# An eight-core audio tower: products of the states written into PSUM, the lower solve further ahead, copies and last-norm pieces moved

## The chip, the cores and the metric

One Trainium2 chip, all 8 of its cores running one program. Each core has 8 of the 64 sequences (256 tokens of width 256) and computes its whole result alone; the cores do not talk. The metric is device time in microseconds of the slowest core. Engines are named as in the profile: PE (TensorE), DVE (VectorE), ACT (ScalarE), POOL (GpSimd), SP (SyncE, which issues the transfers here).

## What is computed

Five stages on h, tokens x 256, in fp32:

```python
h = relu(patches(x) @ W1 + b1) @ W2 + b2
h += delta_rule_attention(layernorm(h))   # 16 heads of 64, 32 steps per sequence
h += experts(layernorm(h))                # 8 experts, each token weighs the best 2
h += state_space(layernorm(h))            # 512 channels x 16 states
h += tanh(((layernorm(h) @ weight) @ aux1) @ aux2 + bias)

# inside the attention, for each step t:
o_t = q_t S + D (q_t . k_t) v_t
S   = a_t (S - b_t k_t (k_t S)) + b_t k_t v_t
# inside the state space, for each channel and each of 16 states n:
h_t[n] = exp(delta_t A[n]) * h_{t-1}[n] + (delta_t u_t) * B_t[n]
y_t    = sum_n h_t[n] * C_t[n] + u_t D
```

## The kernel before, in words

Tokens lie in two subsets of 128 (SUBS = 2). Channels are on the partitions, tokens along the free dimension, so a tile of the state space is 128 x 512: four blocks of channels, each with 128 tokens.

**The attention's solve.** The recurrence of 32 steps is turned into a triangular solve per sequence and head. It is split into a lower half (steps 0 to 15, `low_rows`) and an upper half (`g_rows`). DVE does both by substitution, one product (`solve_product`, L328) and one subtraction (`solve_subtract`, L336) per step; each waits for the one before it in its own half. `LEAD` (L320) says how many lower steps stand before the first upper one; after that the two halves alternate in the loop at L788. When the lower half is done, DVE transposes it (L807, `low_ready`), and when the upper is done, that too (L814, `table_ready`). PE uses them in this order: `attend_own` for both subsets (L473, the term of a token with itself, whose values ACT weighs at L606), `solve_low` for both (L464, values times the lower table, copied by ACT at L628), `attend` for both (L464 again). `of_tokens` issues 64 small products for one subset, 128 matmul records. ACT squares the outcome (L633).

**The state space beside the experts.** Every expert of every subset is a step: 16 steps (`STEPS`), s = 8 to 15 being the second subset's experts, e = s - 8. PE projects expert e+1 up (L981), then expert e down (L998); DVE multiplies gate and up (`dve_act`, L1089) between the two. The state space of the first subset begins in these steps. For each of its 16 states n, DVE multiplies delta u by a row of B (`dve_input`, L1438; "the product") and scans (`dve_state`, L1467; "the scan"), with factors that ACT computes (L1373, four instructions a state). POOL weighs the state with a row of C (L1535), and PE adds the weighed tiles up in a bank (L1220; "gather", two matmul records each). `STATES_BESIDE` gives 9 states (AFTER = 9) to steps e = 3 to 7, the order on DVE being product n+1, scan n. The other 7 states of the first subset and all 16 of the second (s = 9 to 31) follow behind the experts with another form, `dve_input_apart` (L1452): B's rows are spread by PE into PSUM (L1236) and the product is written into PSUM, banks 0 and 5 in turn. For `POOL_INPUTS` the product comes from POOL (L1520) and ACT copies it into the bank (`act_keep_input`, L1358). In the 9 states beside the experts the product lies in scratch, in the very buffer that the scan then overwrites. The rows of B and C come from a copy in DRAM (L1153, L1162); the first four of B from PE (L1246).

**Around it.** `ssm.pe_gates` (L1192, the second half of the input projection, into bank 6) stands at e = 3 for the first subset; ACT takes its tanh at e = 4 and DVE finishes the gate (L1414) at e = 5. After the last expert DVE adds the residual (L1096), then the norm of the second subset runs: mean (L118), centre (L124), square (L130), variance (L135), root (L142, L145), scale (L149), then projection (L1192), ACT's copies (L1308, L1311), DVE's taps (L1404). Beside the second subset's states run the output of the first (`dve_out` L1480, L1275, L1282) and its last layer (`last`: centre L1564, square L1569, variance L1576, root L1583, sum L1595, scale L1602, tanh L1609, add L1615). The order on each engine is written by hand; engines meet through semaphores alone. Each engine runs its instructions in order.

## Time and profile before

| | |
|---|---|
| median of 3 runs | 303.53 us (302.75 to 311.2) |
| the profiled execution | 306.07 us, its slowest core's span 304.2 us |
| spans of the 8 cores in it | 295.8 to 304.2 us; core 1, shown here, is the slowest, core 2 the fastest |
| mean granted clock | core 1 0.912, core 2 0.950 |
| busy | PE 259.0 us (85%), DVE 195.9 (64%), ACT 157.8 (52%), POOL 67.4 (22%) |
| a product written into PSUM (L1452, 16 of them) | 686 ns |
| a product written into scratch with its row in PSUM (L1438, 4) | 670 ns |
| weighing on POOL (L1535) | 1089 to 1150 ns |

The profile is of one core. Times are from the span's start. A row of a timeline has the start, the duration, engine, line, operation, operands and count, and in brackets how long the engine had been idle before it and which instruction ended that. A count over 1 means instructions that follow each other without a gap. The granted clock is the share of the full TensorE clock (2.4 GHz) that was granted; 0.50 is the lower level.

### The profile page before, as it was taken

How to read it: one execution, taken by the hardware profiler on the slowest of the kernel's cores; microseconds unless marked ns; L12 is line 12 of the kernel's file. 1: busy time of each engine (PE TensorE's matmuls, PEld its weight loads, DVE VectorE, ACT ScalarE, POOL GpSimd, SP SyncE). 2: the span in 40 equal slices, each digit the busy share in tenths (PEclk: the TensorE clock that was granted, in tenths of full speed). 3: DMA queues.
4: the chain of work that ended last, by engine and by line, in shares of the span. 5: the costliest groups of instructions: out<-in, count | busy, mean ns of one | idle time of the engine just before them, and what ended most of it. 6: DMA issues, size and time to landing. Idle time of an engine off the chain costs nothing.

```text
span 304.2 us, 5579 instructions; the slowest of 8 cores (295.8 to 304.2 us)
## 1 busy us (share of the span) xinstructions
PE 259.0 (85%) x2204; PEld 202.8 (67%) x2204; DVE 195.9 (64%) x388; ACT 157.8 (52%) x370; POOL 67.4 (22%) x70
## 2 busy tenths in 40 slices
PE   7887989966994776999999999999957989999593
PEld 5665766643783256897999998999946535753153
DVE  0023799999499924624427533759995888796942
ACT  1123586864418522635526131669851477979604
POOL 0010000000000000003503330253654424566710
PEclk9996899995596799999999999999976699999788
DMA  7999999200000000004910000035000003400000
GB/s 132 310 322 322 347 276 320 117 2 0 2 0 1 0 4 4 2 0 114 373 69 0 2 2 1 0 85 197 0 0 2 2 0 97 181 1 2 17 0 17
DMA packets 6875, 25.31 MB, mean 83 GB/s; under 512 B 881, under 2 KB 1713, under 8 KB 5954
## 3 DMA queue, kind: packets, MB, share of 16 engines
q1 hardware_dynamic: 6850, 24.96, 25.8%
q8 instruction: 17, 0.28, 0.4%
q14 instruction: 8, 0.07, 0.1%
HBM read 24.66 MB, written 0.29 MB: 82 GB/s over the span
## 4 chain that ended last, share of the span: by engine, by line
PE 31%; DVE 7%; issue 7%; POOL 4%; DMA 2%; ACT 2%; SPq 0%; ACTq 0%; POOLq 0%; DVEq 0%
PE ps_layers L998 8%; PE ps_layers L981 8%; PE ps_layers L1220 3%; POOL scratch L1535 3%; PE ps_layers L966 3%; PE ps_layers L1192 2%; DMA w_down_early<-b_c 2%; DVE scratch L1404 2%; PE ps_layers L950 1%; DVE scratch L1438 1%; DVE scratch L1467 1%; PE ps_layers L1236 1%; PE ps_layers L118 1%; PE ps_layers L1200 1%; PE ps_layers L135 1%
## 5 line engine op out<-in xcount | busy, mean ns | idle before, releaser
L1373 ACT ACTIVATE scratch<-scratch 128x124 f32<-128x124 f32 x128 | 38.3, 387 | 5.7 <-DVE scratch L1467 4.1
L1220 PE MATMUL ps_layers<-scratch,const 128*128 128x512 f32 x64 | 35.0, 676 | 4.5 <-POOL scratch L1535 4.4
L657 DVE SCALAR_TENSOR_TENSOR scratch<-scratch,vec 128x256 f32<-128x256 f32 x72 | 29.6, 480 | 1.9 <-ACT scratch L540 1.9
L1106 POOL TENSOR_TENSOR scratch<-scratch 128x512 f32<-128x512 f32 x16 | 20.9, 1330 | 42.0 <-DVE scratch L1080 38.6
L1467 DVE TENSOR_TENSOR_SCAN scratch<-scratch,ps_layers 128x512 f32<-128x512 f32 x23 | 26.9, 1205 | 3.5 <-ACT ps_layers L1358 3.4
L1505 POOL MEMSET scratch<- 128x48 f32 x1 | 0.1, 145 | 120.1 <-POOLq L276 120.1
L1535 POOL TENSOR_TENSOR scratch<-scratch,w_up_early 128x512 f32<-128x512 f32 x16 | 18.4, 1150 | 31.7 <-DVE scratch L1467 29.5
L1220 PEld LDWEIGHTS ps_layers<-scratch,const 128*128 128x128 f32 x64 | 12.2, 209 | 19.7 <-POOL scratch L1535 11.0
L382 PE MATMUL ps_layers<-scratch 128*128 128x256 f32 x96 | 25.2, 420 | 0.0
L998 PE MATMUL ps_layers<-scratch 128*128 128x128 f32 x128 | 18.3, 304 | 5.0 <-DVE scratch L1089 5.0
L382 PEld LDWEIGHTS ps_layers<-scratch 128*128 128x128 f32 x96 | 19.9, 212 | 3.9 <-issue 0.5
L998 PEld LDWEIGHTS ps_layers<-scratch 128*128 128x128 f32 x128 | 17.1, 216 | 5.6 <-DVE scratch L1089 5.6
L1535 POOL TENSOR_TENSOR scratch<-scratch,w_down_early 128x512 f32<-128x512 f32 x15 | 16.3, 1089 | 9.6 <-DVE scratch L1467 9.6
L392 PE MATMUL ps_layers<-scratch,const 128*128 128x512 f32 x16 | 10.4, 737 | 8.4 <-DVE scratch L669 7.0
L1080 DVE SCALAR_TENSOR_TENSOR scratch<-scratch,ps_layers 128x512 f32<-128x512 f32 x16 | 10.2, 679 | 10.9 <-ACT scratch L1031 10.9
L981 PE MATMUL ps_layers<-scratch,w_up_early 128*128 128x128 f32 x128 | 16.3, 278 | 0.0
L998 PE MATMUL ps_layers<-scratch,w_down_early 128*128 128x128 f32 x128 | 15.9, 276 | 0.0
L981 PE MATMUL ps_layers<-scratch 128*128 128x128 f32 x128 | 15.7, 276 | 0.0
L981 PEld LDWEIGHTS ps_layers<-scratch,w_up_early 128*128 128x128 f32 x128 | 15.1, 192 | 0.5 <-issue 0.2
L1467 DVE TENSOR_TENSOR_SCAN scratch<-scratch 128x512 f32<-128x512 f32 x9 | 15.4, 1709 | 0.0
L998 PEld LDWEIGHTS ps_layers<-scratch,w_down_early 128*128 128x128 f32 x128 | 15.0, 192 | 0.1
L981 PEld LDWEIGHTS ps_layers<-scratch 128*128 128x128 f32 x128 | 14.9, 192 | 0.1
(223 smaller groups left out, 516.4 us busy)
## 6 DMA issues: line engine op xcount, KB each, us to landing
scratch<-in_Wkqv SPq DMA_DIRECT2D x1, 3072.0 KB, 19.3
scratch<-in_x_and_W SPq DMA_DIRECT2D x4, 512.0 KB, 8.1
w_up_early<-in_W_up SPq DMA_DIRECT2D x4, 512.0 KB, 21.3
w_down_early<-in_W_down SPq DMA_DIRECT2D x4, 512.0 KB, 23.5
scratch<-in_W_up SPq DMA_DIRECT2D x4, 512.0 KB, 8.7
scratch<-in_W_down SPq DMA_DIRECT2D x4, 512.0 KB, 9.6
scratch<-in_Wg SPq DMA_DIRECT2D x1, 1024.0 KB, 21.6
scratch<-in_Wo SPq DMA_DIRECT2D x1, 1024.0 KB, 24.6
```

What stands on the lines that cost most here:

```text
L382: mm = pe.matmul(proj_banks(n)[:, kind * N:(kind + 1) * N], mem.w_kqv[:, kind, k, n * P:(n + 1) * P], xn[:, k, :], start=(k == 0), stop=(k ...
L392: pe.matmul(ps[:, TURN_BANK, :], cst["turn"], acted[n % 2][:, 0:2].rearrange("p a b -> p (a b)"), start=True, stop=True).then_inc(shuffled, 1)
L657: dve.scalar_tensor_tensor(own, padded[n % 2][:, kind * SEQ:(kind + 1) * SEQ, j:j + L], tap_weight(kind, n, j), own, ALU.mult, ALU.add).th ...
L966: mm = pe.matmul(self.ps[:, self.GATE[e], m * P:(m + 1) * P], self.mem.w_b[h, pair, m * P:(m + 1) * P], self.ghid[i][h, pair, :], start=Tr ...
L981: mm = pe.matmul(self.ps[:, self.UP[e % 2], m * P:(m + 1) * P], w_up[:, k, m * P:(m + 1) * P], self.norm.xn[i][:, k, :], start=(k == 0), s ...
L998: mm = pe.matmul(self.ps[:, self.DOWN, c * P:(c + 1) * P], w_down[:, m, c * P:(c + 1) * P], self.acts[e % 2][:, m, :], start=(e == 0 and m ...
L1080: dve.scalar_tensor_tensor(gated, gated, 1.0, self.ps[:, self.GATE[e % 2], :], ALU.add, ALU.mult).then_inc(self.gate_read, 1)
L1106: pool.tensor_tensor(self.gated[s % GATED], self.gated[s % GATED], self.shares_sb[i][:, e:e + 1].broadcast_to([P, FC, P]), ALU.mult).then_ ...
L1220: pe.matmul(self.ps[:, self.SUMS, :], self.mem.cst["ident"], self.weighed[(i * STATES + n) % Y_BUFFERS].rearrange("p a b -> p (a b)"), sta ...
L1373: a = act.activation(out[:, c, :, 1:L], self.delta[i].rearrange("p c (q l) -> p c q l", l=L)[:, c, :, 1:L], ACT.Exp, scale=self.neg_a[:, w ...
L1467: dve.tensor_tensor_scan(state, self.factor[s % FACTORS].rearrange("p a b -> p (a b)"), given, 0.0, ALU.mult, ALU.add).then_inc(self.state ...
L1535: return engine.tensor_tensor(self.weighed[s % Y_BUFFERS], self.state[s % STATE_BUFFERS], self.rows[i][:, n // 2, 1, n % 2:n % 2 + 1, :].b ...
```

## The change

Five edits:

- `LEAD` goes from 6 to 10: four more pairs of lower steps come before the first upper step, each waiting for its predecessor.
- PE runs the own terms of subset 0, both subsets' lower products, then the own terms of subset 1.
- The products of the 9 states beside the experts are written into PSUM: banks 7 and 6 in turn for n = 0 to 3, 7 and 4 for n = 4 to 8. A product of n >= 2 waits until the scan of n-2, which read the same bank, is done (`state_ready` at n-1). The scan reads it from there. The waits for the buffers of the states move from the product to the scan. The gates' projection, tanh and gate move by two experts (3, 4, 5 to 5, 6, 7), since bank 6 is in use; PE's later users of banks 4, 6 and 7 wait for the states.
- State 11 is no longer among `POOL_INPUTS`; ACT's copies for the second subset stand directly behind the factors of their own state (before, behind those of three states later), and one gather moves from before to behind the second norm's variance.
- Pieces of the first subset's last layer move to later states; PE's gates of the second subset move behind the output product.

```diff
-        LEAD = 6
+        LEAD = 10
...
-            for s in range(SUBS):
-                attend_own(s)
-            pe.wait_ge(loads.whole, 1)
-            pe.wait_ge(q_kept, 1)
+            attend_own(0)
             for s in range(SUBS):
                 solve_low(s)
+            attend_own(1)
             for s in range(SUBS):
                 attend(s)
...
             low_product_of(5)
+            for k in range(5, LEAD - 1):
+                low_subtract_of(k)
+                low_product_of(k + 1)
...
     def pe_mean(self, pe, i):
         if i:
             pe.wait_ge(self.delta_ready, i)
+            pe.wait_ge(self.state_ready, AFTER)
...
     def pe_gates(self, pe, i):
         if i:
             pe.wait_ge(self.gate_ready, i)
+        else:
+            pe.wait_ge(self.state_ready, self.GROUP)
...
         if n == 0 and i == 0:
-            pe.wait_ge(self.input_ready, self.GROUP)
+            pe.wait_ge(self.state_ready, AFTER)
...
-        if s >= STATE_BUFFERS:
-            dve.wait_ge(self.weighed_ready, s - STATE_BUFFERS + 1)
+        if n == self.GROUP + 1:
+            dve.wait_ge(self.input_ready, self.GROUP)
+        if n >= 2:
+            dve.wait_ge(self.state_ready, n - 1)
...
-        dve.tensor_tensor(self.state[s % STATE_BUFFERS], self.delta_u[i], row.broadcast_to([P, IC, P]),
-                          ALU.mult).then_inc(self.input_ready, 1)
+        dve.tensor_tensor(self.input_bank(s).rearrange("p (c t) -> p c t", c=IC), self.delta_u[i],
+                          row.broadcast_to([P, IC, P]), ALU.mult).then_inc(self.input_ready, 1)
 
     def input_bank(self, s):
-        return self.ps[:, self.INPUTS[s % 2], :]
+
+        if s >= AFTER:
+            banks = self.INPUTS
+        elif s < self.GROUP:
+            banks = self.SMALL, self.GATES
+        else:
+            banks = self.SMALL, self.SUMS
+        return self.ps[:, banks[s % 2], :]
...
-        given = state
-        if s >= AFTER:
-            given = self.input_bank(s)
+        if s >= STATE_BUFFERS:
             dve.wait_ge(self.weighed_ready, s - STATE_BUFFERS + 1)
...
-                if e == 3:
+                if e == 5:
                     ssm.pe_gates(pe, 0)
...
-            gather(0, 1)
             ssm.norm.variance(pe, 1)
-            gather(1, 2)
+            gather(0, 2)
             ssm.pe_inputs(pe, 1)
...
-            ssm.pe_gates(pe, 1)
             ssm.pe_free_out(pe, 0)
             ssm.pe_out(pe)
+            ssm.pe_gates(pe, 1)
...
+                if n == STATES + 7:
                     last.pe_variance(pe, 0)
-                if n == STATES + 6:
-                    last.pe_sum(pe, 0)
                 if n == STATES + 8:
                     ssm.pe_spread_b(pe, FIRST_GROUP + 5)
+                if n == STATES + 9:
+                    last.pe_sum(pe, 0)
...
-                    if e == 4:
+                    if e == 6:
                         ssm.act_tanh_gate(act, 0)
...
-            ssm.act_keep_input(act, POOL_INPUTS[0])
             ssm.act_factors(act, 0, FACTORS_AFTER)
...
-            ssm.act_keep_input(act, POOL_INPUTS[1])
+            ssm.act_keep_input(act, POOL_INPUTS[0])
...
                 ssm.act_factors(act, 1, n)
-                if n >= 3 and STATES + n - 3 in POOL_INPUTS:
-                    ssm.act_keep_input(act, STATES + n - 3)
+                if STATES + n in POOL_INPUTS:
+                    ssm.act_keep_input(act, STATES + n)
...
-                if n == 11:
+                if n == 12:
                     last.act_tanh(act, 0)
                     ssm.act_tanh_gate(act, 1)
-            ssm.act_keep_input(act, POOL_INPUTS[-1])
...
-                    if e == 5:
+                    if e == 7:
                         ssm.dve_gate(dve, 0)
...
-                if n == STATES + 4:
+                if n == STATES + 6:
                     last.dve_centre(dve, 0)
                     ssm.dve_residual(dve)
-                if n == STATES + 8:
+                if n == STATES + 11:
                     last.dve_scale(dve, 0)
-                if n == STATES + 12:
+                if n == STATES + 14:
+                    ssm.dve_gate(dve, 1)
+                if n == STATES + 15:
                     last.dve_add(dve, 0)
-                if n == STATES + 13:
-                    ssm.dve_gate(dve, 1)
...
-POOL_INPUTS = (AFTER + 2, AFTER + 4, *(STATES + n for n in (2, 4, 8, 10, 14)))
-POOL_INPUT_AT = (AFTER, AFTER + 1, *(max(STATES, s - 3) for s in POOL_INPUTS[2:]))
+POOL_INPUTS = (AFTER + 4, *(STATES + n for n in (2, 4, 8, 10, 14)))
+POOL_INPUT_AT = (AFTER + 1, *(max(STATES, s - 3) for s in POOL_INPUTS[1:]))
```

## Rows read from the trace of the kernel before

**Rows 1.** The page's costliest groups, then the scan's line alone (ns min/median/max, first and last start).

```profile
L1467 DVE TENSOR_TENSOR_SCAN scratch<-scratch,ps_layers 128x512 f32<-128x512 f32 x23 | 26.9, 1205 | 3.5 <-ACT ps_layers L1358 3.4
...
L1467 DVE TENSOR_TENSOR_SCAN scratch<-scratch 128x512 f32<-128x512 f32 x9 | 15.4, 1709 | 0.0
...
L1467 DVE TENSOR_TENSOR_SCAN scratch<-scratch x9: 1209/1750/2294, 207.0 to 229.3; 128x512 f32<-128x512 f32 x9
```

**Rows 2.** Timeline of DVE, core 1, beside the experts and behind them.

```profile
213.22 1.22 DVE L1438 TENSOR_TENSOR scratch<-scratch,w_up_early 128x512 f32<-128x512 f32 x1
...
220.69 0.66 DVE L1438 TENSOR_TENSOR scratch<-scratch,w_up_early 128x512 f32<-128x512 f32 x1
221.27 2.10 DVE L1467 TENSOR_TENSOR_SCAN scratch<-scratch 128x512 f32<-128x512 f32 x1
...
232.51 0.42 DVE L1096 TENSOR_TENSOR hT<-hT,ps_layers 128x256 f32<-128x256 f32 x1 [1.43 <-PE ps_layers L998]
...
244.69 1.23 DVE L1404 SCALAR_TENSOR_TENSOR scratch<-scratch,vec 128x128 f32<-128x128 f32 x1 [0.17 <-ACT scratch L1311]
```

**Rows 3.** Timeline of POOL in the same stretch.

```profile
220.84 1.45 POOL L1535 TENSOR_TENSOR scratch<-scratch,w_up_early 128x512 f32<-128x512 f32 x1 [1.16 <-DVE scratch L1467]
```

**Rows 4.** Timeline of PE in the same stretch.

```profile
209.66 2.05 PE L1192 MATMUL ps_layers<-scratch,w_in 128*128 128x128 f32 x16
...
224.01 3.44 PE L998 MATMUL ps_layers<-scratch 128*128 128x128 f32 x16 [2.77 <-DVE scratch L1089]
229.47 3.01 PE L998 MATMUL ps_layers<-scratch 128*128 128x128 f32 x16 [2.03 <-DVE scratch L1089]
...
236.57 2.08 PE L1220 MATMUL ps_layers<-scratch,const 128*128 128x512 f32 x2
```

**Rows 5.** Windows of core 1: length, busy us of each engine, granted clock, DMA share, GB/s.

```profile
223.00:228.00 5.00, 3.44 (x16) 3.25 (x16) 5.00 (x6) 2.99 (x9) 2.54 (x2) 0.66 0.00 0
...
233.00:238.00 5.00, 5.00 (x16) 3.96 (x17) 3.02 (x5) 0.42 (x1) 0.31 (x1) 0.50 0.01 3
```

**Rows 6.** Timeline of DVE on core 2: the residual, and the first taps.

```profile
227.86 0.42 DVE L1096 TENSOR_TENSOR hT<-hT,ps_layers 128x256 f32<-128x256 f32 x1 [1.73 <-PE ps_layers L998]
...
236.84 3.30 DVE L1404 SCALAR_TENSOR_TENSOR scratch<-scratch,vec 128x128 f32<-128x128 f32 x6
```

**Rows 7.** Timeline of PE, core 1, in the attention.

```profile
99.09 2.66 PE L473 MATMUL ps_layers<-scratch,const 128*128 128x512 f32 x4
103.89 3.59 PE L473 MATMUL ps_layers<-scratch,const 128*128 128x512 f32 x4 [2.14 <-ACT scratch L606]
107.41 2.65 PE L464 MATMUL ps_layers<-scratch 32*32 32x64 f32 x170
...
114.96 2.01 PE L464 MATMUL ps_layers<-scratch 32*32 32x64 f32 x128 [1.89 <-issue]
```

**Rows 8.** Timeline of DVE, core 1, in the attention's solve.

```profile
95.51 0.21 DVE L328 TENSOR_TENSOR scratch<-scratch 128x50 f32<-128x50 f32 x1
95.64 0.27 DVE L336 TENSOR_TENSOR scratch<-scratch 128x108 f32<-128x108 f32 x1
...
102.20 1.04 DVE L807 STREAM_TRANSPOSE scratch<-scratch 128x512 f32<-128x512 f32 x1
...
106.58 0.42 DVE L811 TENSOR_TENSOR scratch<-scratch 128x256 f32<-128x256 f32 x1
107.03 1.06 DVE L814 STREAM_TRANSPOSE scratch<-scratch 128x512 f32<-128x512 f32 x1
```

**Rows 9.** Waits from 232 to the end: who for whom, us in total, times, longest.

```profile
DVE scratch L1467 <- ACT ps_layers L1358: 3.4, 2, 1.9
...
DVE scratch L1480 <- PE ps_layers L1220: 2.7, 1, 2.7
...
DVE scratch L1602 <- PE ps_layers L1595: 0.9, 1, 0.9
```

**Rows 10.** Timeline of ACT, core 1, at the start of the last stage.

```profile
257.13 7.04 ACT L1373 ACTIVATE scratch<-scratch 128x124 f32<-128x124 f32 x24 [0.76 <-DVE scratch L1419]
```

More of the change, by code:

```diff
@@ L1462, in dve_state @@
         state = self.state[s % STATE_BUFFERS].rearrange("p a b -> p (a b)")
-        given = state
-        if s >= AFTER:
-            given = self.input_bank(s)
+        if s >= STATE_BUFFERS:
             dve.wait_ge(self.weighed_ready, s - STATE_BUFFERS + 1)
-        dve.tensor_tensor_scan(state, self.factor[s % FACTORS].rearrange("p a b -> p (a b)"), given, 0.0, ALU.mult,
+        dve.tensor_tensor_scan(state, self.factor[s % FACTORS].rearrange("p a b -> p (a b)"), self.input_bank(s), 0.0, ALU.mult,
                                ALU.add).then_inc(self.state_ready, 1)
```

## The prediction

> **What bounds the kernel now.** The page comes first: PE is busy 85% of the span and DVE 64%, yet neither bounds it throughout. The groups [rows 1] then show one instruction at two prices: the scan of a state takes 1205 ns where its input lies in PSUM (23 times) and 1709 ns where both inputs lie in scratch (9 times, all beside the experts); these nine range from 1209 to 2294 ns. The timelines of DVE, POOL and PE explain the spread. POOL weighs a state beside every second DVE instruction. A scan that meets it takes up to 2.3 us (2.10 at 221.27), a product with both inputs in scratch 1.22 instead of 0.66 [rows 2], and POOL's own 1.09 becomes 1.45 when DVE came first [rows 3]. The PSUM scans are never held: 1205 is their mean with POOL beside them. Meanwhile PE waits for DVE before the down products of the last two experts, 2.77 and 2.03 us [rows 4], and DVE is busy for 5.00 of 5.00 us in the window 223 to 228 [rows 5]. So this stage is bound by DVE, and part of it is DVE waiting for POOL.
>
> The same windows show the aftermath: the granted clock falls to 0.66 and then to 0.50, the lower level (1.2 GHz), after PE has waited. Core 2 is the comparison, since its clock was higher at this place: from the residual to the first tap it needs 227.86 to 236.84, 9.0 us [rows 6]; core 1, the slowest, needs 232.51 to 244.69, 12.2 us [rows 2].
>
> In the attention, PE runs the own terms of subset 1 from 103.89 and starts the lower products only at 107.41 [rows 7], though their table was written at 102.20 + 1.04 = 103.24 [rows 8]. In the last stage DVE waits 3.4 us, in two waits, for ScalarE's copy of an input, and 2.7 us for PE's last gather [rows 9].
>
> **Part a, the attention.** Four pairs of lower steps move ahead of the upper solve. Nothing is added, but a step that alternates with the other solve costs DVE little: the lower product at 95.51 occupies 0.13 us before the next starts; an instruction that waits for its predecessor costs its duration and 0.03 more (106.58 to 107.03) [rows 8]. Eight lower steps of some 0.22 alone are 8 x 0.25 = 2.0 us instead of 8 x 0.13 = 1.0. The upper table, ready at 107.03 + 1.06 = 108.09, comes near 109.1. The lower table is spared the four upper pairs that stood before it, about 3.1 us, and pays the 1.0: 101.1. PE finishes the own term of subset 0 at 99.09 + 2.66 = 101.75, so the lower products start there, 5.7 us earlier. The own term of subset 1 (2.66 to 3.59 us) follows them and ends at 109.1 to 110.4, and the upper products need the table of 109.1. Those of subset 0 ended near 116.3 (of the 128 matmuls from 114.96, 87 were theirs), after a gap of 1.89 marked issue [rows 7]. Without a gap 128 matmuls take 2.01: end at 111.3, 5 us earlier; with gaps as before 3.3 earlier. Bounds 1 and 5; I take **3.3**, since the gaps follow the number of instructions, which stays.
>
> **Part b, products into PSUM.** Nine scans at 1.205 instead of 15.4 in sum: 15.4 - 10.8 = 4.6 us [rows 1]. One of them stands behind the last expert's product, so about 4.1 lie before it. Against this: a product now waits for the scan just before it. At four places (n = 2, 3, 6, 8) no expert's work lies between; the overlap of 0.08 that 220.69 + 0.66 and 221.27 show goes, and 0.03 comes: 4 x 0.1 = 0.4. The products of n = 6 and 8 start as POOL starts on the same scan; losing to it costs 1.22 - 0.66 = 0.56 each [rows 2], so 0 to 1.1; I take 0.5. The gate's 0.6 leaves the way of the last expert's product. Sum to that product: 4.1 - 0.4 - 0.5 + 0.6 = **3.8** (2.7 to 4.3). Writing a product into PSUM costs nothing new, as the 16 of the later stage show in the table above. PE's gate projection, 2.05 us at 209.66 [rows 4], moves to where PE waited; its own wait, for states 0 to 3, is over by then. PE's blocks from 204.9 on, about ten of sixteen matmuls at 1.9, end near 224 if nothing stops them, before DVE's new end, so PE does not take over.
>
> What a scan from PSUM costs, rows decide: 1205 ns against 1209 for the one in scratch that met nobody [rows 1]. The Trainium skill says otherwise (VectorE: DVE Perf Modes, the section on the TRN2 errata): its table gives a Vector instruction 58 fixed cycles with an SBUF source and 120 with a PSUM source. By that, an estimate, the nine scans would pay 9 x 62 cycles at 0.96 GHz, 0.6 us, and the sum below would be 13.3 instead of 13.9; the rows do not show this difference.
>
> **Part c, the clock behind it.** PE waits less before the last two down products (about 3 us in place of 4.8, with the gates in between). Where the clock then stays, the last one takes 2.05, as the sixteen matmuls at 209.66 do, instead of 3.01, and the stretch to the first tap is core 2's 9.0 plus 0.6 for the product that DVE takes over from POOL and ScalarE: 9.6 against 12.2. Together 1.0 + 2.6 = 3.6. Where the clock falls, there remains the gather (2.08 us at 236.57, at half clock [rows 4]), which moves behind the variance, less the product: 1.4. The slowest of eight cores counts and I cannot exclude a fall on one, so I take the middle, **2.5** (0.5 to 3.6; a loss is not among the bounds, since PE only gets busier). ScalarE is freed of a copy and POOL of a product; neither was on the path. The write and reads of b_c through SP keep their order and shift along.
>
> **Part d, the last stage.** The copy for state 18 stood behind six sets of factors, 257.13 to 264.17 [rows 10]; now it stands behind three, at about 260.8, when POOL has just staged it (POOL's queue is unchanged there). The two waits of 3.4 us go, and the one of 0.9 before the last norm's scaling too [rows 9], as that moves back three states. New: with a copy due at state s, ScalarE waits for state s-2 and has 0.6 + 1.2 until the factors of s+1 are there, while DVE does a product and a scan, 1.9: just even. Behind the factors of state 28 now lie a table load, tanh and tanh gate, 2.6 us, and I work out 1.0 us of DVE waiting before state 29. DVE gains 3.4 + 0.9 - 1.0 = 3.3. Then the gathers: they ran late at half clock, so DVE waited 2.7 [rows 9], where one at full clock takes about 1.1; the new ones come 2 us apart and keep up: 0.3 to 1.6 more, take 1.0. Against it, a PE that is less busy may carry the lower clock into the closing products, up to 2.5. I take **4.3** (1.0 to 5.5).
>
> Sum: 3.3 + 3.8 + 2.5 + 4.3 = 13.9 us. The profiled execution took 306.07 us (span 304.2 and 1.9 around it), which gives 292.2; it lies 2.5 above the median 303.53 of the three runs, and from that the forecast is 303.53 - 13.9 = **289.6 us**. Its own range: 286 to 294.
>
> **Rivals.** (1) The clock falls all the same. For it: [rows 5] show it on core 1, and PE still has waits of 1 to 2 us. Part c gives 1.4, part d loses 2.5: 3.3 + 3.8 + 1.4 + 1.8 = 10.3, so 293.2 us. Against: core 2 was spared at the same waits.
> (2) The waits only move on. POOL, released by the same scan as the next product, gets in first and holds DVE at n = 5 to 8, 4 x 0.56 = 2.2, so part b gives 2.1; part c 0.5; in the last stage new waits for copies and factors leave 1.0; attention 1.5. Sum 5.1, so 298.4 us. For it: the product at 213.22 took 1.22. Against: at 220.69 DVE was first [rows 2] and POOL paid [rows 3]. The Trainium skill (SBUF — State Buffer, the section on its two separate sides) has it as a lock: whichever of a Vector instruction with two SBUF inputs and a GpSimd instruction starts first holds the shared pair throughout, and the other stops. The rows agree with it.
> (3) Slower: ScalarE's lead in the last stage is lost. Place: the factors behind the copies. Price: if each of 16 sets is computed only after a scan releases it, 16 x 1.2 = 19.2 [rows 10], with part d's 4.3 gone: 303.5 - 9.6 + 19.2 = 313.1 us. It decides once ScalarE's work per state exceeds DVE's. Against: 16 sets at 1.17, five copies and about 4 us of the rest are near 26 us; DVE has about 28.
>
> **How the numbers follow.** Forecast 0.58, rival 1 0.20, rival 2 0.14, rival 3 0.04, better than 284 in 0.04. About 2%, 6 us, is what a measurement of this kernel can tell from no change; so faster (below 297.4) 0.58 + 0.20 + 0.04 = 0.82, within it 0.14, slower 0.04. The range 284 to 297 leaves out rivals 2 and 3 and the best case: about 0.2.
>
> **What would show it.** Part a: the lower table at 101, the first lower product right behind the own term, ScalarE's squares 3 to 5 us earlier. Part b: nine scans of 1.2 us; products of n = 6 and 8 at 0.7 (mine) or 1.2 (rival 2). Part c: a granted clock near 1 between the residual and the taps, 9.6 us long. Part d: no DVE wait ended by ScalarE's copy, one of 1 us before state 29. The forecast is wrong if DVE rests beside the experts, if factors end DVE's waits in the last stage again and again, or if the closing products run at half clock.

## The result, and the profile after

The changed kernel takes 0.9644 of the time of the one before, with an interval of 0.9589 to 0.9698. On the 303.53 us of before that is 292.7 us, 10.8 less; the forecast was 289.6, 13.9 less. In some executions of every kernel two or more cores ran at a lower granted clock (a mean of about 0.86 instead of 0.94) and took some 10 us longer; ratios and totals leave these executions out, so that of the changed kernel those of 292.26 and 292.42 us count, and of c_best11, the last kernel below, none does. The profiled execution took 292.42 us, its slowest core's span is 290.6.

Stage by stage, as the median of the eight cores of each profiled execution, in us:

| stage | before | after | gain | forecast |
|---|---|---|---|---|
| a: transpose of the first upper rows (L785, after L783) to ScalarE's second square in the attention | 26.75 | 22.68 | 4.1 | 3.3 |
| from there to the first subset's delta (L1419, after L1423) | 84.37 | 84.37 | 0 | 0 |
| b: from there to the end of the last expert's product (L1089, after L1090) | 25.14 | 22.70 | 2.4 | 3.8 |
| c: from there to the first tap of the second subset (L1404, after L1408) | 15.1 | 13.8 | 1.3 | 2.5 |
| first tap to the first output (L1480, after L1491) | 16.66 | 16.66 | 0 | 0 |
| d: first output to the second | 32.5 | 28.94 | 3.6 | 4.3 |
| closing | 9.89 | 9.88 | 0 | (within d) |

In c the core decides: before 12.4 to 16.1, after 12.2 to 14.6. The medians' gains sum to 11.4, and the median of the eight spans fell by 11.6, from 299.8 to 288.2. The latest cores, core 1 of before and core 6 of after, gain only 0.7 in c (15.3 to 14.6). Put in for the 1.3 this would make the sum 10.8, just what the ratio gives; but that would be luck and no confirmation, since the same two cores gain 5.75 in a and 4.0 in d.

**The page.** The scan's groups, two of 1205 and 1709 ns in [rows 1], are now one. The first row is the granted clock in 40 slices of 7.3 us:

```profile
PEclk9999999996569799999999999999997599999999
...
L1478 DVE TENSOR_TENSOR_SCAN scratch<-scratch,ps_layers 128x512 f32<-128x512 f32 x32 | 38.0, 1207 | 2.3 <-ACT ps_layers L1362 1.4
```

All 32 scans cost 1207 ns, and ScalarE's copies end 1.4 us of the waits before them instead of 3.4. The clock still falls in the two slices from 218 to 232 (7 and 5).

**Beside the experts.** The timeline of DVE on core 6, to be laid beside [rows 2]; L1444 writes a product, L1478 scans:

```profile
210.08 1.26 DVE L1444 TENSOR_TENSOR ps_layers<-scratch,w_up_early 128x512 f32<-128x512 f32 x1
...
212.50 0.70 DVE L1444 TENSOR_TENSOR ps_layers<-scratch,w_up_early 128x512 f32<-128x512 f32 x1
...
215.96 1.21 DVE L1478 TENSOR_TENSOR_SCAN scratch<-scratch,ps_layers 128x512 f32<-128x512 f32 x1
217.28 1.62 DVE L1444 TENSOR_TENSOR ps_layers<-scratch,w_up_early 128x512 f32<-128x512 f32 x1
218.81 1.21 DVE L1478 TENSOR_TENSOR_SCAN scratch<-scratch,ps_layers 128x512 f32<-128x512 f32 x1
```

And POOL, which here multiplies shares of an expert (L1107) and weighs states (L1546), with [rows 3]:

```profile
209.51 2.96 POOL L1107 TENSOR_TENSOR scratch<-scratch 128x512 f32<-128x512 f32 x2
212.54 1.60 POOL L1546 TENSOR_TENSOR scratch<-scratch,w_up_early 128x512 f32<-128x512 f32 x1
...
217.25 1.09 POOL L1546 TENSOR_TENSOR scratch<-scratch,w_up_early 128x512 f32<-128x512 f32 x1 [1.76 <-DVE scratch L1478]
```

The scans are never held, but the products are. The one of state 6 starts 0.04 before POOL (212.50 against 212.54), takes 0.70, and POOL pays with 1.60 instead of 1.09. The one of state 8 starts 0.03 after POOL (217.28 against 217.25): POOL takes its 1.09, and the product 1.62. State 5's, at 210.08, now meets POOL's shares and takes 1.26.

**Behind the experts.** The timeline of PE, beside [rows 4], and the windows of the same core (columns as in [rows 5]):

```profile
220.65 2.90 PE L999 MATMUL ps_layers<-scratch 128*128 128x128 f32 x16 [3.03 <-DVE scratch L1090]
224.06 1.22 PE L118 MATMUL ps_layers<-hT,const 128*128 128x128 f32 x4 [0.51 <-DVE hT L1097]
225.21 2.93 PE L1240 MATMUL ps_layers<-scratch,const 32*128 32x128 f32 x12
228.06 1.22 PE L135 MATMUL ps_layers<-scratch,const 128*128 128x128 f32 x4
229.08 3.28 PE L1224 MATMUL ps_layers<-scratch,const 128*128 128x512 f32 x4
```

```profile
221.00:228.00 7.00, 6.49 (x32) 5.80 (x30) 3.27 (x6) 0.42 (x1) 1.28 (x2) 0.55 0.01 2
228.00:233.00 5.00, 5.00 (x17) 3.15 (x17) 5.00 (x8) 3.23 (x7) 1.84 (x2) 0.61 0.01 3
```

The two waits of 2.77 and 2.03 have become one, of 3.03. Behind it the granted clock is 0.55 and 0.61, so mostly the lower level (1.2 GHz).

**The attention.** PE again, beside [rows 7]:

```profile
97.64 2.45 PE L473 MATMUL ps_layers<-scratch,const 128*128 128x512 f32 x4
100.34 2.65 PE L464 MATMUL ps_layers<-scratch 32*32 32x64 f32 x175 [0.25 <-DVE scratch L808]
104.41 1.35 PE L464 MATMUL ps_layers<-scratch 32*32 32x64 f32 x81 [1.42 <-issue]
105.69 1.99 PE L473 MATMUL ps_layers<-scratch,const 128*128 128x512 f32 x4
108.32 2.67 PE L464 MATMUL ps_layers<-scratch 32*32 32x64 f32 x170 [0.64 <-DVE scratch L815]
111.85 1.44 PE L464 MATMUL ps_layers<-scratch 32*32 32x64 f32 x86 [0.85 <-issue]
```

The lower products (L464) follow the first own term (L473) after 0.25, the second own term stands between them and the upper ones, and there are two gaps marked issue.

**The last stage.** DVE's waits there, beside [rows 9], and the ScalarE row behind the first:

```profile
265.42 0.37 ACT L1594 ACTIVATE scratch<-ps_layers,const 128x128 f32<-128x128 f32 x1 [2.02 <-PE ps_layers L1587]
...
267.80 1.22 DVE L1478 TENSOR_TENSOR_SCAN scratch<-scratch,ps_layers 128x512 f32<-128x512 f32 x1 [1.41 <-ACT ps_layers L1362]
...
273.85 1.22 DVE L1478 TENSOR_TENSOR_SCAN scratch<-scratch,ps_layers 128x512 f32<-128x512 f32 x1 [0.83 <-issue]
...
280.76 0.88 DVE L1491 SCALAR_TENSOR_TENSOR scratch<-ps_layers,scratch 128x128 f32<-128x128 f32 x4 [1.22 <-PE ps_layers L1224]
```

Three waits of 1.41, 0.83 and 1.22 stand where two for copies (3.4 in all), 0.9 and 2.7 stood. The closing products are not slower: 9.88 us against 9.89.

### The profile page after: what moved, and what is told of

It reads as the page before. It is cut to its first block, busy times and chain, and to the rows that moved or that the text cites. A ratio compares the mean times of both kernels' runs of the same rounds, so it can differ in the third digit from the quotient of the medians.

```text
span 290.6 us, 5581 instructions; the slowest of 8 cores (285.3 to 290.6 us)
## 1 busy us (share of the span) xinstructions
PE 253.0 (87%) x2206; PEld 200.4 (69%) x2206; DVE 193.5 (67%) x389; ACT 157.1 (54%) x369; POOL 65.9 (23%) x69
## 4 chain that ended last, share of the span: by engine, by line
PE 35%; DVE 10%; ACT 7%; issue 2%; ACTq 0%; DVEq 0%
PE ps_layers L999 7%; PE ps_layers L982 7%; PE ps_layers L1224 6%; DVE scratch L1478 3%; ACT scratch L1377 2%; PE ps_layers L967 2%; PE ps_layers L1196 2%; DVE ps_layers L1444 2%; PE ps_layers L1240 2%; DVE scratch L1408 2%; PE ps_layers L951 1%; PE ps_layers L1279 1%; PE ps_layers L135 1%; PE ps_layers L1264 1%; PE ps_layers L1211 1%
## 5 line engine op out<-in xcount | busy, mean ns | idle before, releaser
L1478 DVE TENSOR_TENSOR_SCAN scratch<-scratch,ps_layers 128x512 f32<-128x512 f32 x32 | 38.0, 1207 | 2.3 <-ACT ps_layers L1362 1.4
L1224 PE MATMUL ps_layers<-scratch,const 128*128 128x512 f32 x64 | 32.0, 629 | 3.0 <-POOL scratch L1546 3.0
L1107 POOL TENSOR_TENSOR scratch<-scratch 128x512 f32<-128x512 f32 x16 | 20.9, 1330 | 42.0 <-DVE scratch L1081 38.6
L1546 POOL TENSOR_TENSOR scratch<-scratch,w_up_early 128x512 f32<-128x512 f32 x16 | 18.0, 1127 | 30.0 <-DVE scratch L1478 21.4
L1224 PEld LDWEIGHTS ps_layers<-scratch,const 128*128 128x128 f32 x64 | 11.5, 198 | 17.2 <-issue 8.9
L382 PE MATMUL ps_layers<-scratch 128*128 128x256 f32 x96 | 22.5, 385 | 0.7 <-ACT scratch L538 0.7
L382 PEld LDWEIGHTS ps_layers<-scratch 128*128 128x128 f32 x96 | 17.7, 189 | 4.2 <-ACT scratch L538 1.1
L999 PE MATMUL ps_layers<-scratch 128*128 128x128 f32 x128 | 16.7, 287 | 4.1 <-DVE scratch L1090 4.1
L999 PEld LDWEIGHTS ps_layers<-scratch 128*128 128x128 f32 x128 | 15.7, 200 | 4.6 <-DVE scratch L1090 4.6
L1546 POOL TENSOR_TENSOR scratch<-scratch,w_down_early 128x512 f32<-128x512 f32 x15 | 16.4, 1098 | 8.2 <-DVE scratch L1478 8.2
L392 PE MATMUL ps_layers<-scratch,const 128*128 128x512 f32 x16 | 10.7, 756 | 8.4 <-DVE scratch L667 6.7
L982 PE MATMUL ps_layers<-scratch 128*128 128x128 f32 x128 | 15.8, 277 | 0.0
L982 PEld LDWEIGHTS ps_layers<-scratch,w_up_early 128*128 128x128 f32 x128 | 15.1, 192 | 0.5 <-issue 0.2
L982 PEld LDWEIGHTS ps_layers<-scratch 128*128 128x128 f32 x128 | 14.9, 192 | 0.2
L1090 DVE TENSOR_TENSOR scratch<-scratch,ps_layers 128x512 f32<-128x512 f32 x16 | 10.9, 678 | 6.3 <-POOL scratch L1107 3.3
```

What stands on the lines that cost most here:

```text
L382: mm = pe.matmul(proj_banks(n)[:, kind * N:(kind + 1) * N], mem.w_kqv[:, kind, k, n * P:(n + 1) * P], xn[:, k, :], start=(k == 0), stop=(k ...
L392: pe.matmul(ps[:, TURN_BANK, :], cst["turn"], acted[n % 2][:, 0:2].rearrange("p a b -> p (a b)"), start=True, stop=True).then_inc(shuffled, 1)
L982: mm = pe.matmul(self.ps[:, self.UP[e % 2], m * P:(m + 1) * P], w_up[:, k, m * P:(m + 1) * P], self.norm.xn[i][:, k, :], start=(k == 0), s ...
L999: mm = pe.matmul(self.ps[:, self.DOWN, c * P:(c + 1) * P], w_down[:, m, c * P:(c + 1) * P], self.acts[e % 2][:, m, :], start=(e == 0 and m ...
L1090: dve.tensor_tensor(self.acts[s % 2].rearrange("p a b -> p (a b)"), self.gated[s % GATED].rearrange("p a b -> p (a b)"), self.ps[:, self.U ...
L1107: pool.tensor_tensor(self.gated[s % GATED], self.gated[s % GATED], self.shares_sb[i][:, e:e + 1].broadcast_to([P, FC, P]), ALU.mult).then_ ...
```

## The experiments

Twelve kernels ran. The stages of each are read from one profiled execution, core by core; the last two were also timed in five rounds.

### The attention: order alone, lead alone

The kernel before with only the order of PE's work changed (b_order):

```diff
-            for s in range(SUBS):
-                attend_own(s)
-            pe.wait_ge(loads.whole, 1)
-            pe.wait_ge(q_kept, 1)
+            attend_own(0)
             for s in range(SUBS):
                 solve_low(s)
+            attend_own(1)
```

> The kernel before with one edit: PE runs subset 1's own terms behind both lower products. Lower solve still 6 steps ahead. Read on every core: from the start of the solve's first table (the transpose of the upper half's first rows) to ScalarE's second square, 26.3 to 28.1 us before, 22.4 to 23.3 in the changed kernel. Theory A (the order is what gained): PE can start the lower products when the lower table is there, 11.5 us after the transpose, instead of 13.7 to 15.6; the second square comes 1.8 to 3 us earlier, and the 10-step lead is worth the remaining 1 to 2. Theory B (order and lead are worth nothing apart): under 1 us, since the lower table at 11.5 is nearly as late as the old start.

Measured, on cores 0 to 3: the second square comes at 24.07 to 25.05 us, median 24.3, instead of 26.75; the lower table stays at 11.48. So the order alone gives about 2.5.

The kernel before with only LEAD = 10 and its four pairs of steps (b_lead):

```diff
-        LEAD = 6
+        LEAD = 10
...
             low_product_of(5)
+            for k in range(5, LEAD - 1):
+                low_subtract_of(k)
+                low_product_of(k + 1)
```

> The kernel before with one edit: 10 lower steps ahead instead of 6; PE's order as before. Theory A: the lower table ends 9.25 us after the transpose instead of 11.47 and the upper one 17.3 instead of 16.3, but PE stands in subset 1's own terms until 13.7 or later, so the second square moves by less than 0.5 us. Theory B (the early table itself gains): 1.5 us or more.

Measured: lower table 9.24 instead of 11.48, upper table 17.33 instead of 16.34, second square 26.70 instead of 26.75 at the median (25.7 to 27.9 over the cores): nothing. PE on core 1 of b_order, the rows with gaps of its core 2, and core 1 of b_lead:

```profile
101.96 4.13 PE L464 MATMUL ps_layers<-scratch 32*32 32x64 f32 x175 [2.49 <-DVE scratch L805]
106.45 1.35 PE L464 MATMUL ps_layers<-scratch 32*32 32x64 f32 x81 [0.35 <-issue]
107.73 1.99 PE L473 MATMUL ps_layers<-scratch,const 128*128 128x512 f32 x4
```

```profile
102.58 1.35 PE L464 MATMUL ps_layers<-scratch 32*32 32x64 f32 x81 [1.43 <-issue]
...
109.47 1.44 PE L464 MATMUL ps_layers<-scratch 32*32 32x64 f32 x86 [1.01 <-issue]
```

```profile
101.48 1.96 PE L473 MATMUL ps_layers<-scratch,const 128*128 128x512 f32 x4 [2.87 <-ACT scratch L606]
103.37 2.64 PE L464 MATMUL ps_layers<-scratch 32*32 32x64 f32 x170
107.22 1.99 PE L464 MATMUL ps_layers<-scratch 32*32 32x64 f32 x127 [1.22 <-issue]
111.10 2.01 PE L464 MATMUL ps_layers<-scratch 32*32 32x64 f32 x128 [1.89 <-issue]
114.83 1.45 PE L464 MATMUL ps_layers<-scratch 32*32 32x64 f32 x87 [1.72 <-issue]
```

With the order alone, PE waits 2.49 for the lower table and then, on this core, runs the products mostly at the lower clock (4.13 for 175, where 170 take 2.65). Core 0 does so too; cores 2 and 3 wait as long (2.65 and 2.62) and keep the upper level (2.65 for 175), and are 0.2 to 1.0 earlier at the second square. With the lead alone the table is early, but PE is still waiting for the second own term's input, 2.87. And all 512 small products stand in one row, with three gaps of 4.8 us together. Each edit removes one of two waits at the same place; together, in the changed kernel, they give 4.1, more than the sum of the two.

### Products into PSUM alone

The kernel before with the edit of part b, its waits and the moved gate, and nothing else (b_psum):

```diff
-        dve.tensor_tensor(self.state[s % STATE_BUFFERS], self.delta_u[i], row.broadcast_to([P, IC, P]),
+        dve.tensor_tensor(self.input_bank(s).rearrange("p (c t) -> p c t", c=IC), self.delta_u[i],
...
-                if e == 3:
+                if e == 5:
                     ssm.pe_gates(pe, 0)
```

> The kernel before with the 9 products beside the experts in PSUM, the waits this needs and the gates' projection, tanh and gate two experts later; all else as before. From the delta to the end of the last expert's product: 25.14 us before, 22.70 in the changed kernel, on all cores. Theory A (the whole of it is this edit): 22.7, scans all near 1.21 us, the product of state 8 near 1.6 beside POOL. From the residual to the first tap: 12.2 or 9.0 as before, depending on the clock. Theory B (the other edits help): over 23.5.

Measured: 22.70 to the last expert's product on all cores, the very number of the changed kernel, so b is this edit's. But from the residual to the first tap all eight cores take 8.93, where the changed kernel has 9.6 to 11.7. The wait is as long (3.0), but the fall of the clock is over sooner (PE, core 1):

```profile
223.28 3.67 PE L998 MATMUL ps_layers<-scratch 128*128 128x128 f32 x16 [3.02 <-DVE scratch L1089]
227.46 0.71 PE L118 MATMUL ps_layers<-hT,const 128*128 128x128 f32 x4 [0.51 <-DVE hT L1096]
...
230.82 1.02 PE L1223 MATMUL ps_layers<-scratch,const 128*128 128x512 f32 x2
```

The down product pays 3.67, and the mean behind it is already at the upper level again (0.71 against 1.22); on cores 0 and 3 not even the down product pays (2.14 from the last expert's product to the residual). From the last expert's product to the first tap, this kernel takes 12.6 at the median, 1.2 less than the changed one.

### The third load of rows, waited for one product earlier

On the changed kernel (a_rowwait). State 8's product carried one wait more than state 6's, for its rows; here that wait sits at the product before:

```diff
-        if n >= self.GROUP and n in ROW_PIECES:
-            dve.wait_ge(self.rows_in[i * ROW_LOADS + ROW_PIECES.index(n)], 16)
+        if n >= self.GROUP and n + 1 in ROW_PIECES:
+            dve.wait_ge(self.rows_in[i * ROW_LOADS + ROW_PIECES.index(n + 1)], 16)
+        if n == self.GROUP:
+            dve.wait_ge(self.rows_in[i * ROW_LOADS + ROW_PIECES.index(n)], 16)
```

> The changed kernel with one edit: DVE's wait for the third transfer of B's rows stands one product earlier, so the product of state 8 waits for the scan alone. In the changed kernel it starts 0.11 us behind the scan, POOL 0.08 behind it, and it takes 1.62 us; the product of state 6 starts 0.03 behind its scan and takes 0.70. Theory A (a race for the shared pair, lost by one more wait): it starts 0.04 behind and takes 0.7, POOL's weighing then about 1.6; from the delta to the last expert's product 21.8 instead of 22.7. Theory B (state 8 loses for another reason, as the rows' transfer or POOL's queue): still 1.2 to 1.6, and 22.7.

Measured: 21.71 instead of 22.70 on every core. DVE and POOL on core 2:

```profile
214.82 0.70 DVE L1446 TENSOR_TENSOR ps_layers<-scratch,w_up_early 128x512 f32<-128x512 f32 x1
...
214.87 1.60 POOL L1548 TENSOR_TENSOR scratch<-scratch,w_up_early 128x512 f32<-128x512 f32 x1 [1.75 <-DVE scratch L1480]
```

The scan before ends at 214.79 (213.58 + 1.21). POOL starts 0.08 behind it, as it did in the changed kernel (217.17 and 217.25). The product starts 0.03 behind it instead of 0.11, and now POOL pays. So one wait instruction, worth some 0.08 us, cost 0.99 us. The Trainium skill (SBUF — State Buffer, SBUF: two separate sides) puts it as an exclusive lock that whichever of the two starts first holds for its whole instruction; this run agrees, 0.05 us being enough to decide it.

The edit did more than that. PE's wait before the last down product is 2.04 instead of 3.03, and the stretch from the last expert's product to the first tap takes 12.2 at the median instead of 13.8; on three cores it is still 14.6.

### Idle products ahead of the last down product

On the changed kernel (a_warm), ten records of idle products, 2.32 us, in PE's wait:

```diff
+                if e == EXPERTS - 1:
+                    mem.keep_warm(pe, ps[:, moe.UP[0], 0:IDLE], 5)
                 moe.pe_down(pe, 1, e, 0)
```

> The changed kernel with ten idle matmul records (2.3 us at full clock) of 256 columns in PE's wait of 3.0 us before the last down product, in a bank that nobody reads. Theory A (the clock falls because PE rests there): granted clock near 1 from the residual to the taps on all cores, that stretch 10.1 us everywhere instead of 11.5 on five of eight, down product 2.05 instead of 2.9. Theory B (the fall has other causes, as work before it or the chip as a whole): half of the cores still at 11.5.

Measured: from the last expert's product to the residual 2.14, to the tap 9.31, on all eight cores, 11.45 together instead of 12.2 to 14.6. PE on core 7:

```profile
216.71 2.32 PE L83 MATMUL ps_layers<-idle 128*128 128x256 f32 x10
219.91 2.05 PE L999 MATMUL ps_layers<-scratch 128*128 128x128 f32 x16 [0.87 <-DVE scratch L1090]
...
225.19 1.88 PE L1224 MATMUL ps_layers<-scratch,const 128*128 128x512 f32 x4
```

The wait is 0.87, the down product costs 2.05 instead of the 2.90 of core 6 above, the two gathers 1.88 instead of 3.28. Only idle work was added, and the same instructions take less time, so this gain, 2.4 us at the median, is the clock. On four cores (2, 4, 5 and 7) the last stage came out 0.4 to 1.1 longer (29.3 to 30.0): there DVE waits 1.6 to 2.2 for the last gather instead of 1.2, and on core 2 the granted clock from 270 to 275 is 0.72, though PE had no wait of 1 us in that stage. Two cores of a_rowwait (0 and 2) had the same, with a last stage of 29.93.

### The gathers behind the projection

On the changed kernel (a_gather):

```diff
-            gather(0, 2)
             ssm.pe_inputs(pe, 1)
-            gather(2, AFTER)
+            gather(0, AFTER)
```

> The changed kernel with both gathers of states 0 and 1 behind the second projection instead of before it. From the residual to the first tap: 11.5 to 11.65 us on the cores at half clock, 10.0 to 10.2 on the others. Theory A (PE reaches the projection late because of the gathers, 3.3 us for four records at half clock): about 1.5 us less on slow cores, 10.1, and 0.5 to 1 less on the others. Theory B (DVE's two products and scans bound it): under 0.5 less; or POOL, now waiting longer for the gathers, holds the taps.

Measured: residual to tap 10.8 to 12.0, no better; tap to output 19.2 to 23.9 instead of 16.4 to 16.7. Core 7, DVE and then POOL:

```profile
234.23 7.44 DVE L1408 SCALAR_TENSOR_TENSOR scratch<-scratch,vec 128x128 f32<-128x128 f32 x12 [1.42 <-ACT scratch L1315]
...
250.60 0.69 DVE L1423 SCALAR_TENSOR_TENSOR scratch<-ps_layers,scratch 128x512 f32<-128x512 f32 x1 [2.85 <-ACT scratch L1355]
...
234.46 1.09 POOL L1546 TENSOR_TENSOR scratch<-scratch,w_up_early 128x512 f32<-128x512 f32 x1 [12.53 <-PE ps_layers L1224]
```

The gathers free the buffers in which POOL puts its weighed states. Without them POOL stood 12.5 us and then worked through its arrears during the taps: twelve taps took 7.44 instead of 4.96. Later DVE waits 2.85 for delta, where the changed kernel has 0.7. On this core PE waited before the projection and the granted clock was 0.50 from 225 to 230 and 0.65 from 230 to 235; that this is why delta came late was not tried by itself. Two gathers of 1 to 2 us ahead of the projection are the cheaper place.

### State 11's product back on GpSimd

On the changed kernel, with state 11's copy and product on ScalarE and GpSimd and one gather on either side of the variance, as before (a_pool11):

```diff
-            ssm.norm.variance(pe, 1)
-            gather(0, 2)
+            gather(0, 1)
+            ssm.norm.variance(pe, 1)
+            gather(1, 2)
...
-POOL_INPUTS = (AFTER + 4, *(STATES + n for n in (2, 4, 8, 10, 14)))
+POOL_INPUTS = (AFTER + 2, AFTER + 4, *(STATES + n for n in (2, 4, 8, 10, 14)))
```

> The changed kernel with state 11's copy and product given back to ScalarE and GpSimd, and one gather of each pair on either side of the variance, as in the kernel before. Theory A (the three microseconds of TensorE's silence ahead of the last down product set the clock of what follows, and on how many cores the second projection then runs slow is decided by the gathers' place beside it): from the residual to the first tap 8.9 to 9.7 instead of 9.6 to 11.7, since with the products in PSUM and this order all cores had 8.93. Theory B (these places cost nothing and the six early spreads, or luck of the clock, made the difference): unchanged, 9.6 to 11.7. Both: the taps to the output within 0.5 of 16.5 if GpSimd's extra product is hidden there, up to 1.5 more if it holds the shared pair.

Measured: four cores take 8.93 from residual to tap, four 12.2. Both theories had missed that: the order has two outcomes and not one. With the order of before, 2 of 8 cores were quick in the profile before, 5 in b_order, 5 in b_lead, 8 in b_psum, 5 in b_copies and 4 here, while the order of the change gives values between, 9.3 to 11.9 in five kernels (the changed one, a_rowwait, a_warm, a_var and a_gates). So it trades the two for the middle, and no run shows it to gain: from the last expert's product to the first tap the medians are 13.9 here, 12.6 in b_psum and 13.8 in the changed kernel. What decides between 8.93 and 12.2 on a core was not found.

### The last stage: copies alone, the gate, the variance

The kernel before with only ScalarE's copies moved right behind their own factors (b_copies):

```diff
-                if n >= 3 and STATES + n - 3 in POOL_INPUTS:
-                    ssm.act_keep_input(act, STATES + n - 3)
+                if STATES + n in POOL_INPUTS:
+                    ssm.act_keep_input(act, STATES + n)
```

> The kernel before with one edit: ScalarE's copies for the second subset stand directly behind the factors of their own state. From the first output product of DVE to the second: 31.6 to 33.0 us before, 28.94 in the changed kernel. Theory A (the copies gained it): 2.5 to 3.5 us less, DVE no longer waits for a copy. Theory B (the moved pieces of the last norm gained it): under 1.5 us less, and new waits of DVE for factors or for the norm's pieces take the copies' place.

Measured: first output to second 31.56 to 31.61 on all cores, against 31.64 to 33.05 of before. Waits of core 0 in this stage (who for whom, total, times, longest):

```profile
DVE scratch L1602 <- PE ps_layers L1595: 2.4, 1, 2.4
DVE scratch L1564 <- PE ps_layers L1282: 1.7, 1, 1.7
...
DVE scratch L1467 <- ACT ps_layers L1358: 0.8, 1, 0.8
```

The waits for copies fall from 3.4 to 0.8, but DVE is now at the last norm's pieces earlier than their input: 2.4 for the sum (0.9 before) and 1.7 for the output product (0.7 before). The copies were worth only 0.1 to 1.5 while the pieces stood where they stood; both together give 3.6.

The changed kernel with the gate products ahead of the first output again (a_gates):

```diff
-            ssm.pe_free_out(pe, 0)
-            ssm.pe_out(pe)
-            ssm.pe_gates(pe, 1)
+            ssm.pe_gates(pe, 1)
+            ssm.pe_free_out(pe, 0)
+            ssm.pe_out(pe)
```

> The changed kernel with the second subset's gate products of TensorE ahead of the first output's freeing and product again, as in the kernel before; the pieces of the last norm stay where the change puts them. It tells what of the last stage's gain is this one swap. Theory A (the pieces and the copies made the gain): from the first output to the second 28.9 to 29.5 instead of 28.94, the output's product some 1 to 2 us later and hidden. Theory B (the swap let the output's residual come in time for the centre, before the swap a wait of 1.7): 30.3 to 31.

Measured: 28.9 to 29.0 on six of eight cores, 29.92 and 29.05 on cores 3 and 7, two of the four whose mean granted clock was only 0.85 to 0.87. This swap is worth nothing; what gains are the copies and the pieces.

The changed kernel with the last norm's variance two gathers earlier on PE (a_var):

```diff
-                if n == STATES + 7:
+                if n == STATES + 5:
                     last.pe_variance(pe, 0)
```

> The changed kernel with PE's variance of subset 0's last norm two gathers earlier. In the changed kernel ScalarE waits 2.0 us for it, its next factors and the copy for state 26 come late and DVE waits 1.4 us for that copy. Theory A: ScalarE's wait falls under 0.5, DVE's wait goes, from first to second output product 27.6 instead of 28.94. Theory B (DVE only meets the next late thing, the factors of state 29 or POOL's weighing): 28.5 or more.

Measured: 28.00 on six cores and 28.54 on two, instead of 28.94. ScalarE's 2.02 falls to 0.31 and DVE's 1.41 is gone. In its place DVE waits 1.65 for the sum (core 1), which the edit left where it was:

```profile
269.36 0.42 DVE L1613 TENSOR_TENSOR scratch<-ps_layers,scratch 128x256 f32<-128x256 f32 x1 [1.65 <-PE ps_layers L1606]
```

### What the experiments add up to

a_rowwait, a_warm and a_var together, and the sum one gather earlier too (c_best):

```diff
-                if n == STATES + 9:
+                if n == STATES + 8:
                     last.pe_sum(pe, 0)
```

> The changed kernel with the three edits that gained when run alone (the third rows' wait one product earlier; ten records of idle products ahead of the last down product; the last norm's variance two gathers earlier) and the norm's sum one gather earlier as well. If the gains add: to the last expert's product 21.7 instead of 22.7, from there to the first tap 11.5 instead of 13.8, first output to second 28.0 less the 0.9 that the wait for the sum still took, about 27.2; together about 5.0 us, so some 287.5 us, and 0.948 of the kernel before. If the clock's saving is already in the others or the row wait moves the phase of the clock: 288.5 to 290.

Measured: 0.9434 of the kernel before (0.9348 to 0.9519), from only two executions of each, 286.82 and 287.58 us beside 303.94 and 304.94; this comparison is on record as unclear. The interval lies below the changed kernel's too, and the stages say the same. They are 21.70, then 11.45 at the median, and 27.22: 1.0, 2.4 and 1.7 less than the changed kernel, 5.1 in sum, and 292.3 less 287.2 is 5.1. The window that had 0.55 on core 6:

```profile
221.00:228.00 7.00, 5.89 (x35) 4.35 (x36) 5.76 (x10) 3.64 (x8) 3.17 (x4) 1.00 0.01 5
```

On cores 3 and 4 the same stretch takes 12.0 and 12.2. PE of core 3, with its longest wait from 196 on, and the gathers in which the clock fell:

```profile
206.19 2.05 PE L999 MATMUL ps_layers<-scratch 128*128 128x128 f32 x16 [0.84 <-DVE scratch L1090]
...
224.96 3.46 PE L1224 MATMUL ps_layers<-scratch,const 128*128 128x512 f32 x4
```

The granted clock there is 1.00 up to 225 and 0.52 from 225 to 228.5. So the clock can fall here with no long wait ahead of it; why it did on two cores is open.

The same with state 11's product back on GpSimd, as in a_pool11 (c_best11):

> The same as the combination, with state 11's copy and product back on ScalarE and GpSimd and the gathers on either side of the variance as in the kernel before. If only the clock made the difference between 8.9 and 12.2 in this order, and the idle products keep it up: residual to first tap 8.9 instead of 9.3 on all cores, total 0.4 shorter than the combination's. If not: 12.2 on some cores again and up to 3 us longer.

Measured: residual to tap 8.94 on all eight cores, tap to output 16.58 instead of 16.43, so 0.2 less in sum. With the idle products ahead of it, the order of before does not show its second outcome of 12.2 on any core of this execution. The ratio on record, 0.9797 (0.9676 to 0.9918), can't be read against c_best's, as no execution counts. Cores 0, 1, 6 and 7 of the profiled one span 280.6 to 283.4 us, cores 2 to 7 of c_best's 280.5 to 285.2.

## Why the prediction was right, and where it was not

The sign and the rough size were right: 10.8 us gained of 13.9 forecast, inside the range. By its own steps:

**Part a, 3.3 forecast, 4.1 measured.** The lower table moved by -2.24 (forecast 103.24 to 101.1, -2.1) and the upper by +0.99 (+1.0), so the price of a step alone against one that alternates was right. The lower products came right behind the own term (0.25), the squares within the forecast 3 to 5 us. The term that was off is the gaps, which "follow the number of instructions, which stays". They were three, 4.35 us on core 1 (1.02, 1.89 and 1.44), and are two, 2.27 on core 6, with four long products between the halves. The two that [rows 7] does not show:

```profile
111.08 1.99 PE L464 MATMUL ps_layers<-scratch 32*32 32x64 f32 x127 [1.02 <-issue]
...
118.42 1.45 PE L464 MATMUL ps_layers<-scratch 32*32 32x64 f32 x87 [1.44 <-issue]
```

That this was an effect of order, cores 2 and 3 of b_order show, at the upper clock: 2.44 and 2.56 in two gaps, where b_lead still has three on every core. That the four long products give the instructions behind them time to come in is a guess; no run separates it.

**Part b, 3.8 forecast, 2.4 measured.** Laid out by the distance from one start to the next on DVE: the eight scans ahead of the last expert's product 13.05 before (core 1) and 9.58 after (core 6), so 3.5, where 4.1 - 0.4 = 3.7 was forecast; the gate 0.6, as forecast; the nine products 6.38 before and 8.02 after, a loss of 1.6 where 0.5 was taken and 1.1 was the bound. This is the step that failed, and it puts the part below its own bound of 2.7. It was asked of states 6 and 8 whether they lose to POOL; state 6 did not, state 8 lost 0.95 and not 0.56, since POOL was only 0.03 ahead and nearly its whole 1.09 had to be waited for, where the product of 1.22 that gave the price ([rows 2], at 213.22) had met a POOL already 0.43 into its work:

```profile
212.79 1.09 POOL L1535 TENSOR_TENSOR scratch<-scratch,w_up_early 128x512 f32<-128x512 f32 x1 [1.16 <-DVE scratch L1467]
```

State 5, not asked about, lost 0.58: the gate that had kept it away from POOL's shares was gone. a_rowwait confirms state 8; state 5 is read from the timeline and wasn't tried. Rival 2 named this mechanism, with four places; it was new at two (n = 5 and 8), and state 7's product was held before as after (1.21 and 1.23).

By the rule of the Trainium skill that was weighed in the prediction (VectorE: DVE Perf Modes, the TRN2 errata), the forecast would have been 13.3 instead of 13.9. The scans do not show what it rests on: 1207 ns is the mean of all 32 from PSUM, against 1209 for the shortest of those from scratch [rows 1].

**Part c, 2.5 forecast, 0.7 to 1.3 measured.** The sum of PE's waits before the last two down products was right, 3.0. That they would be one piece was not asked. The clock fell behind it on all eight cores, for some in the down product, for others in the gathers; of the two cores that had come through with 12.4 before, core 2 now took 14.6. "A loss is not among the bounds, since PE only gets busier" was the wrong sentence: it took less waiting for a clock no worse. a_warm shows that filling this one wait gives 2.4 back at the median. Whether it matters that the wait is in one piece is not shown: b_psum has the same 3.0, and behind its down product all eight cores run at the upper level. A clock that falls all the same is rival 1's mechanism, and it happened in this part but not in the last stage, where the closing products stayed at the upper level. Its total, 293.2, lies nearer to the 292.7 than the forecast does, though by other terms.

**Part d, 4.3 forecast, 3.6 measured.** The wait before state 29 was forecast as 1.0 and is 0.83 (273.85); the 0.9 before the scaling is gone; the gather's wait fell by 1.5 (2.7 to 1.22), of the 0.3 to 1.6 allowed. These terms are read from core 1 of before, whose gathers were late; on cores 0, 3 and 5 the stage took 31.64, and the gain is 2.7 instead of core 1's 4.0. A wait of 0.7 before the last norm's centre, for the output product, is gone as well and was in no term. The wrong term is "the two waits of 3.4 us go": 1.4 stayed, as ScalarE's copy for a scan now stood behind the norm's root, which waited 2.02 for a variance that PE had queued behind a gather. The move of pe_variance was in the diff and was costed at nothing. a_var, which lets the variance run two gathers sooner, takes 0.9 of it back.

**The base.** The rows came from an execution 2.5 us above the median, and from its slowest core, whose attention took 28.1 us where the median core took 26.75. Between the two profiled executions the difference is 306.07 - 292.42 = 13.65, nearly the forecast 13.9; but 5.8 of it is the attention (28.14 to 22.39), where core 1 happened to be late. So the agreement of these two totals is luck: it hides that a came out larger and b, c and d smaller than forecast.

## What to carry to other kernels

Two edits at one place are to be priced together: lead and order were worth 0 and 2.5 alone and 4.1 together, copies and pieces 0.1 to 1.5 and 3.6. Where DVE and POOL are released by the same instruction, lay out who starts first to a few hundredths: one more semaphore wait on the loser's queue cost 1 us, and moving it one instruction up took that back. When an edit shortens a stage that TensorE waits on, do not take less waiting for a better clock: read the granted clock behind the waits that are left, and try idle products in the longest. Here they gave 2.4 at the median, but in c_best the clock still fell on two cores of eight.

## What was not expected of the hardware

- The race for the pair that DVE and POOL share was decided by 0.03 to 0.05 us, and one wait instruction more delays DVE by about 0.08 (0.11 behind the scan against 0.03).
- Rows of 32x32 products at the upper clock have gaps marked issue of 0.7 to 2.2 us after every 127 to 175 of them, and fewer where four long products stand between. Where the products ran mostly at the lower clock the first gap of b_order shrank to 0.35 (core 1, 4.13 for 175) or was not there (core 0, 5.44 for 256).
- TensorE's wait of 3.0 us was followed by the lower clock in the changed kernel and in b_psum on nearly every core, but how much of the work behind it ran slowly differed: one down product (3.67, then 0.71 for the mean), or all up to the second gather (2.90, 1.22, 1.22, 3.28). With 2.3 us of idle products and 0.87 of waiting it did not fall there on any core of a_warm; with the same products and no wait it did on two cores of c_best.
